# Two self-attentions: softmax sums from a column of ones in the values, and the causal mask of the first added by TensorE

### What is the reference?

```python
def _L0_attn_ref(x, wq, bq, wk, bk, wv, bv, wo, bo):      # T = 64 tokens, HD = 32
    q, k, v = proj(wq, bq), proj(wk, bk), proj(wv, bv)
    scores = jnp.einsum('bhqd,bhkd->bhqk', q, k) * scale
    mask = jnp.triu(jnp.full((t, t), NEG, jnp.float32), k=1)
    attn = jax.nn.softmax(scores + mask, axis=-1)
    out = jnp.einsum('bhqk,bhkd->bhqd', attn, v)
    return out.transpose(0, 2, 1, 3).reshape(b, t, d) @ wo + bo

def _L1_attn_ref(x, W_qkv, b_qkv, W_out, b_out):          # blocks of L = 64, no mask
    q, k, v = jnp.split(x @ W_qkv.T + b_qkv, 3, axis=-1)
    attn = jax.nn.softmax(jnp.einsum('bhnld,bhnmd->bhnlm', qb, kb), axis=-1)
    out = jnp.einsum('bhnlm,bhnmd->bhnld', attn, vb)
    return out @ W_out.T + b_out
```

### What was edited?

In the first self-attention, each score region of 64 x 64 is now opened by a product of the identity with the causal mask (64 rows of contraction, bf16), and the three score products (32 rows of contraction) are added to it. VectorE's branch for n = 0 is gone: both attentions now take the maxima straight from PSUM and write the differences bank by bank. The high half of the values gets 34 columns for each head, 32 values and a one in the 33rd, so that the products with the values carry the sum of the weights as a 33rd column; VectorE's sum over the weights is gone, and it inverts that column, 8 numbers for each row and bank, after the product instead. ScalarE's and VectorE's copies of the values keep their sizes and get other strides; ScalarE writes the ones once for each half and attention.

```diff
-        vb = home_halves(16, 4, "p (b g e) -> p b g e", b=8, g=8)
+        vb_hi = home(16, 4.25, BF16, "p (b g e) -> p b g e", b=8, g=8)
+        vb_lo = [[carve(big, 32 * h + 20.25 + b / 2, 0.5, BF16, "p (g e) -> p g e", g=8) if b < 7 else
+                  carve(spare, h / 2, 0.5, BF16, "p (g e) -> p g e", g=8) for b in range(8)] for h in range(2)]
...
@@ TensorE, scores @@
                     for o, m, b2 in parts:
                         t0 = u * P + b2 * S
                         q, k = (cut(hd[h], lambda y: y[32 * r:32 * r + 32, m, t0:t0 + S]) for hd in (qh, kh))
-                        pe.matmul(o, q[0], k[0], start=True, stop=False)
+                        if n == 0:
+                            pe.matmul(o, identb[0:S, 0:S], causal[0:S, :], start=True, stop=False)
+                        pe.matmul(o, q[0], k[0], start=n != 0, stop=False)
                         pe.matmul(o, q[0], k[1], start=False, stop=False)
                         ins = pe.matmul(o, q[1], k[0], start=False, stop=True)
...
@@ TensorE, soft @@
-                        bank = open_bank(key, h)[:, 0:256].rearrange("p (j r d) -> p j r d", j=2, r=4)
+                        bank = open_bank(key, h)[:, 0:8 * (AD + 1)].rearrange("p (j r d) -> p j r d", j=2, r=4)
...
-                                    ins = product(bank[64 * b2:64 * b2 + 64, j, r],
-                                                  [(cut(pT, lambda y: y[rows_, u % 2, 4 * j + r, b2 * S:(b2 + 1) * S]),
-                                                    cut(vb[h], lambda y: y[rows_, 2 * u + b2, 4 * j + r, :]))])
+                                    o, g = bank[64 * b2:64 * b2 + 64, j, r], 4 * j + r
+                                    ph, pl = (y[rows_, u % 2, g, b2 * S:(b2 + 1) * S] for y in pT)
+                                    v1 = vb_hi[h][rows_, 2 * u + b2, g, 0:AD + 1]
+                                    pe.matmul(o, ph, v1, start=True, stop=False)
+                                    pe.matmul(o[:, 0:AD], ph, vb_lo[h][2 * u + b2][rows_, g, :], start=False, stop=False)
+                                    ins = pe.matmul(o, pl, v1, start=False, stop=True)
...
@@ ScalarE @@
+                    if u == 0:
+                        act.activation(vb_hi[h][:, :, :, AD], ones[:, 0:64].rearrange("p (b g) -> p b g", b=8), ACT.Copy)
...
@@ VectorE, weigh @@
-                if n == 0:
-                    for r in range(4):
-                        key = "s", n, h, u, r
-                        produced(dve, key)
-                        dve.tensor_tensor(prob[:, u % 2, r], raw[:, r], causal[:].unsqueeze(1).to_broadcast([P, 4, S]), ALU.add)\
-                            .then_inc(freed_of(key), 1)
-                    for r in range(4):
-                        evacuated(dve, ("s", n, h, u, r))
-                    flat = prob[:, u % 2].rearrange("p r m s -> p (r m) s")
-                    c.link(dve.tensor_reduce(s_max[:, u % 2], flat, AX.X, ALU.max))
-                    dve.tensor_tensor(flat, flat, s_max[:, u % 2].unsqueeze(2).to_broadcast([P, AH, S]), ALU.subtract).then_inc(p_max, 1)
-                    return
...
@@ VectorE, soft @@
-                    dve.wait_ge(p_exp, (2 * n + h) * HT + u + 1)
-                    c.link(dve.reduce_sum(s_sum[:, u % 2], prob[:, u % 2].rearrange("p r m s -> p (r m) s"), AX.X))
-                    c.link(dve.reciprocal(s_sum[:, u % 2], s_sum[:, u % 2]))
...
+                    for m in range(2):
+                        bank = produced(dve, ("o", n, h, u, m))[:, 0:8 * (AD + 1)].rearrange("p (j r d) -> p j r d", j=2, r=4)
+                        raw.append(bank[:, :, :, 0:AD])
+                        dve.reciprocal(inverse[:, m], bank[:, :, :, AD]).then_inc(sum_inverse, 1)
+                    for m in range(2):
+                        dve.wait_ge(sum_inverse, 2 * turned_sums + m + 1)
+                        dve.tensor_tensor(obuf[:, u % 2].rearrange("p (j m r d) -> p j m r d", j=2, m=2, r=4)[:, :, m], raw[m],
+                                          inverse[:, m].unsqueeze(3).to_broadcast([P, 2, 4, AD]), ALU.mult)\
+                            .then_inc(freed_of(("o", n, h, u, m)), 1)
```

More of the change, by code:

```diff
@@ L292, in build @@
         block_used = sem("block_used")
-        p_max, p_exp, bv_ready, x_mixed = map(sem, ("p_max", "p_exp", "bv_ready", "x_mixed"))
+        p_exp, bv_ready, x_mixed, sum_inverse = map(sem, ("p_exp", "bv_ready", "x_mixed", "sum_inverse"))
         om_ready, mix_a, mix_b, mix_hi, mix_lo = map(sem, ("om_ready", "mix_a", "mix_b", "mix_hi", "mix_lo"))
@@ L1771, in heads @@
                     key = "v", n, h, u
-                    bank = produced(act, key).rearrange("p (j m e) -> p j m e", j=2, m=2)
+                    bank = produced(act, key).rearrange("p (j m r e) -> p j m r e", j=2, m=2, r=4)
+                    if u == 0:
+                        act.activation(vb_hi[h][:, :, :, AD], ones[:, 0:64].rearrange("p (b g) -> p b g", b=8), ACT.Copy)
                     for b2 in range(2):
                         for m in range(2):
-                            ins = act.activation(vb[h][0][64 * m:64 * m + 64, 2 * u + b2].rearrange("p (j r) e -> p j (r e)", j=2),
-                                                 bank[64 * b2:64 * b2 + 64, :, m, :], ACT.Copy)
+                            ins = act.activation(vb_hi[h][64 * m:64 * m + 64, 2 * u + b2, :, 0:AD].rearrange("p (j r) e -> p j r e", j=2),
+                                                 bank[64 * b2:64 * b2 + 64, :, m], ACT.Copy)
                     ins.then_inc(hi_of(key), 1)
@@ L1780, in exp @@
             def exp(n, h, u):
-                if n == 0:
-                    act.wait_ge(p_max, h * HT + u + 1)
-                else:
-                    for r in range(4):
-                        evacuated(act, ("s", n, h, u, r))
+                for r in range(4):
+                    evacuated(act, ("s", n, h, u, r))
                 p = prob[:, u % 2].rearrange("p r m s -> p (r m s)")
@@ L2572, in heads @@
                     key = "v", n, h, u
-                    bank = hi_made(dve, key).rearrange("p (j m e) -> p j m e", j=2, m=2)
+                    bank = hi_made(dve, key).rearrange("p (j m r e) -> p j m r e", j=2, m=2, r=4)
                     for b2 in range(2):
                         for m in range(2):
-                            hi, lo = (x[64 * m:64 * m + 64, 2 * u + b2].rearrange("p (j r) e -> p j (r e)", j=2) for x in vb[h])
-                            ins = dve.tensor_tensor(lo, bank[64 * b2:64 * b2 + 64, :, m, :], hi, ALU.subtract)
+                            rows_, b = slice(64 * m, 64 * m + 64), 2 * u + b2
+                            hi, lo = (x.rearrange("p (j r) e -> p j r e", j=2)
+                                      for x in (vb_hi[h][rows_, b, :, 0:AD], vb_lo[h][b][rows_]))
+                            ins = dve.tensor_tensor(lo, bank[64 * b2:64 * b2 + 64, :, m], hi, ALU.subtract)
                     ins.then_inc(freed_of(key), 1)
@@ L2628, in soft @@
                     yield
+                    inverse = s_sum[:, u % 2, 0:16].rearrange("p (m j r) -> p m j r", m=2, j=2)
+                    turned_sums = (2 * n + h) * HT + u
+                    raw = []
                     for m in range(2):
[L2630 to L2634, removed]
+                        bank = produced(dve, ("o", n, h, u, m))[:, 0:8 * (AD + 1)].rearrange("p (j r d) -> p j r d", j=2, r=4)
[6 more added lines that the diff above has]
+                            .then_inc(freed_of(("o", n, h, u, m)), 1)
                     yield
```

### What did one profiled run look like?

How to read it: one execution, slowest core, us unless ns; L and a number is a source line. 1 busy time by engine, 2 the same in 40 slices (tenths; PEclk the granted TensorE clock), 3 DMA queues, 4 the chain that set the end, 5 groups by cost and what they waited for, 6 DMA issues and landing times.

```text
span 1388.1 us, 29043 instructions
## 1 busy us (share of the span) xinstructions
PE 1264.1 (91%) x11394; PEld 732.2 (53%) x11502; DVE 879.8 (63%) x2053; ACT 583.4 (42%) x1165; POOL 385.6 (28%) x328
## 2 busy tenths in 40 slices
PE   6878899999999999999988979998998998799998
PEld 3346677788544444444454554444445555565553
DVE  6869999988432222004667784869895666666751
ACT  3547899999432222220323252422222423242520
POOL 3001100000243233221142110533430089994300
PEclk9989999999999999999999989999999997789999
DMA  7214453210254236752113110443440001110001
GB/s 218 80 55 122 124 169 112 83 53 26 62 124 102 76 91 145 221 134 76 46 18 92 33 47 0 124 105 89 117 121 1 0 33 60 58 39 1 1 24 38
DMA packets 73926, 108.30 MB, mean 78 GB/s; under 512 B 14920, under 2 KB 31816, under 8 KB 73800
## 3 DMA queue, kind: packets, MB, share of 16 engines
q1 hardware_dynamic: 49288, 74.73, 17.2%
q0 software_dynamic: 18816, 23.07, 9.4%
q10 hardware_dynamic: 5696, 8.76, 2.0%
HBM read 121.22 MB, written 2.10 MB: 89 GB/s over the span
## 4 chain that ended last, share of the span: by engine, by line
PE 67%; DVE 24%; issue 4%; ACT 3%; DMA 2%; DVEq 0%; SPq 0%; ACTq 0%
PE psum L675 41%; PE psum L1027 7%; PE psum L1351 4%; PE psum L684 3%; PE psum L913 2%; DVE stats L2150 2%; DVE big L2366 2%; DVE big L2360 2%; PE psum L1039 1%; DMA ybuf<-in_ctx_dram 1%; PE psum L888 1%; PE psum L690 1%; DVE big L2118 1%; PE psum L1339 1%; PE psum L906 1%
## 5 line engine op out<-in xcount | busy, mean ns | idle before, releaser
L675 PE MATMUL psum<-y_mem,ring_hi 128*128 128x512 bf16 x867 | 265.1, 385 | 11.6 <-DVE y_mem L2088 4.1
L3146 POOL TENSOR_TENSOR ring_lo<-stage,ring_hi 128x512 bf16<-128x512 f32 x128 | 152.0, 1212 | 192.5 <-DMA ring_hi<-in_L_xattn_Wff_dram 76.3
L675 PE MATMUL psum<-ring_hi,y_mem 128*128 128x512 bf16 x551 | 165.1, 385 | 5.9 <-DVE ring_lo L2703 3.3
L675 PE MATMUL psum<-y_mem,ring_lo 128*128 128x512 bf16 x440 | 169.5, 385 | 0.3
L675 PEld LDWEIGHTS psum<-y_mem,ring_hi 128*128 (+1 forms) x896 | 87.2, 99 | 112.2 <-issue 9.2
L1473 ACT ACTIVATE big<-psum 100x512 bf16<-100x512 f32 (+3 forms) x208 | 109.7, 560 | 26.4 <-PE psum L684 20.3
L675 PE MATMUL psum<-ring_lo,y_mem 128*128 128x512 bf16 x347 | 115.3, 384 | 3.6 <-issue 1.7
L3141 POOL DMA_DIRECT2D ring_hi<-in_L_xattn_Wff_dram x12 | 9.6, 799 | 347.0 <-DVE big L2385 307.2
L2474 DVE TENSOR_TENSOR side<-psum,ybuf 128x512 f32<-128x512 f32 x32 | 22.1, 692 | 117.0 <-ACT ybuf L1718 117.0
L675 PEld LDWEIGHTS psum<-ring_hi,y_mem 128*128 128x128 bf16 x576 | 56.8, 99 | 72.1 <-issue 7.9
L2366 DVE TENSOR_TENSOR big<-psum,big 100x512 bf16<-100x512 f32 x128 | 87.0, 680 | 9.0 <-ACT big L1473 8.4
(11 more groups left out here) (291 smaller groups left out, 2801.3 us busy)
## 6 DMA issues: line engine op xcount, KB each, us to landing
big<-in_ctx_dram SPq DMA_DIRECT2D x64, 200.0 KB
stage<-in_L_xattn_Wff_dram SPq DMA_DIRECT2D x12, 1024.0 KB, 5.3
ybuf<-in_ctx_dram SPq DMA_DIRECT2D x50, 200.0 KB
ring_hi<-in_L_xattn_Wff_dram POOLq DMA_DIRECT2D x12, 512.0 KB, 7.4
ybuf<-in_L_ffn_W_fc_dram ACTq DMA_DIRECT2D x16, 256.0 KB, 3.7
ybuf<-in_L_ffn_W_proj_dram ACTq DMA_DIRECT2D x16, 256.0 KB, 4.2
stage<-in_L_ffn_W_fc_dram SPq DMA_DIRECT2D x4, 1024.0 KB, 5.1
stage<-in_L_ffn_W_proj_dram SPq DMA_DIRECT2D x4, 1024.0 KB, 5.4
```

Source lines behind the costliest of these rows:

```text
L675: ins = pe.matmul(bank, l, r, start=n == 0, stop=n == len(passes) - 1)
L3146: ins = pool.tensor_tensor(lo[:, k], src[:, k], hi[:, k], ALU.subtract)
```

### How long did it take before?

| What | Value |
|---|---|
| Time, median of 3 runs (lowest to highest) | 1395.33 us (1394.85 to 1398.56) |
| Span of the profiled execution | 1388.1 us |
| TensorE (PE) busy | 1264.1 us, 91% |
| VectorE (DVE) busy | 879.8 us, 63% |
| ScalarE (ACT) busy | 583.4 us, 42% |
| Chain that ended last, by engine | PE 67%, DVE 24%, issue 4%, ACT 3%, DMA 2% |
| First self-attention's scores (trace) | 701.8 us to about 812 us of the span |
| Second self-attention's last scores (trace) | 1226.0 us |

### What did the forecast say?

TensorE and VectorE were taken to bound the first self-attention together. About 78 us more on TensorE, less waits and some 13 us of VectorE's gain, left about 55 us slower: 1450 us, range 1395 to 1475.

### Faster or slower?

The kernel now needs 6.9% more time.

The changed kernel takes 1489.57 us (1489.27 to 1494.24) against 1395.41 us: 1.0695 times the time before, 95% interval 1.0671 to 1.072. The profiled execution has a span of 1487.6 us against 1388.1 us. The two spans differ by 99.5 us and the two times by 94.2 us, so a difference between stretches of these two traces can be off by some 5 us.

A forecast was written before the change was run, and what follows sets the result against it.

The forecast's parts named there:

- VectorE would lose about 26 us of work, half of it on the chain, 13 us of gain: VectorE, both attentions: about 2.3 us a tile saved in the first, 1 us in the second; perhaps half on the chain.
- a change of depth costs about 0.15 us and a region 0.35 us: First attention's scores on TensorE: switching between 64-row and 32-row products costs about 0.15 us, 64 changes a tile.
- gap of 0.17 us: Trace before: last 64-row product with the values to first 32-row score, 0.17 us, where neighbours are 15 ns apart.
- a tile's scores would take 11 us, and eight tiles 78 us more: First attention on TensorE: a tile's scores take 11 us instead of 1.3, eight tiles about 78 us more.
- some of it would fall into waits, and VectorE's gain come off, so that 55 us remained: Of TensorE's 78 us, some falls into waits and 13 us or so of VectorE's gain come off: about 55 us slower.
- it could end at 1386 us if the gap was one of waits for banks: Rival: 32 masks cost about 0.4 us a tile, half VectorE's gain comes through; faster by over 0.3% had chance 0.22.

### Why the direction was right and the size too small

The measured outcome, 1489.57 us against 1395.41 us, comes from TensorE's alternation between two depths of product in the first attention's scores. The 64-row mask product opened each of 32 regions a tile, with three 32-row score products behind it; from the mask to the first score passed 0.15 us, from the last score to the next mask 0.12 us, where products of one depth had followed each other every 13 ns. With the same products in another order (the eight masks of a bank, then its 24 scores: 8 changes of depth a tile instead of 64) the kernel took 1396.09 us, so 93.5 us of the loss went with the order alone. The Trainium skill (TensorEngine Tiling (Array Packing), Key Properties) states that a change of tiling mode drains TensorE; these starts agree.

- **That VectorE would lose about 26 us of work, half of it on the chain, 13 us of gain.** Too much. The column of ones alone, with the mask left on VectorE, took 1390.18 us, 4.8 us less than before. The move of the mask gained nothing: with the masks on TensorE and few changes of depth the kernel took 1396.09 us, and with mask products as deep as the scores, and so no change inside a tile's scores, 1402.47 us, both more than with the mask on VectorE. In these two, eight tiles with 1.2 to 1.6 us more of products each put 10 to 13 us on TensorE, and from 700 to 830 us VectorE waited 14.6 and 13.6 us for the scores, where it waited 0.8 us with the mask on its own side.
- **That a change of depth costs about 0.15 us and a region 0.35 us.** Right, from a single gap of 0.17 us in the trace before: from mask to score took 0.15 us and back 0.12 us, and a region 0.35 us, at the granted clock 1.00.
- **That a tile's scores would take 11 us, and eight tiles 78 us more.** Too little, since this held only at the full clock. Between 2.4 and 5.7 us into each tile's scores the granted clock fell from 1.00 to 0.50 (2.4 to 1.2 GHz), and a region then took 0.48 us. The eight tiles' scores went from 10.46 to 109.5 us, 99.0 us more. At 0.35 us the 256 regions would have taken about 90 us, so some 20 us of this are the lower clock's.
- **That some of it would fall into waits, and VectorE's gain come off, so that 55 us remained.** This is the step that failed most. From the first scores of the first attention to those of the second, the stretch grew by 102.4 us (409.6 to 512.0): 99.0 us in the scores themselves, 7.3 us between the scores of neighbouring tiles (84.8 to 92.1 us), and 3.9 us less behind the last tile's. VectorE waited 98.4 us for the last score products of the eight tiles. No part of the scores' growth shows as taken in by waits: in the trace after, TensorE starts nothing else between the first and the last product of a tile's scores, no projection of the other half either.
- **That it could end at 1386 us if the gap was one of waits for banks.** The gap of 0.17 us was the change of depth, as the order of the products shows: with the same products and the masks of a bank in a row, 93.5 us of the loss were gone.

The predicted 1450 us was 40 us short: about 20 us for the clock, and about 18 us more because 23 us were taken off (78 to 55) for waits and for VectorE's gain, of which some 5 us came, all in the second attention's stretch as far as the starts of the scores show. The prediction had no term for the clock.

What stays open: why the kernel with two mask products of 32 rows is 6 us slower than the one with the masks in a row, though its scores take less time a tile where nothing stands between their banks (2.5 to 2.6 against 2.85 us). The traces do not hold this difference: the profiled execution of the slower kernel is its fastest of four, 1396.89 us, and that of the other its slowest of ten, 1399.85 us.

### What carries over to other kernels?

Before small products are put between others, compare the depth and width of their tiles in the trace's rows, and count the changes: here each cost some ten neighbours' worth of time, and the cure was to do all of one shape and then all of the other. Work moved to another engine is a gain only if that engine has time to spare in the same stretch; here TensorE had none to spare, as VectorE's waits of some 14 us for the scores show. And what an engine with a fixed order of work does longer in the middle of a chain is not hidden by the waits of the others: subtract nothing for overlap unless a row shows the other work that would run meanwhile.

### What did the runs show of the hardware beyond what was expected?

- TensorE's granted clock fell to 0.50 while the 64 and 32-row products alternated, and the profile counted the engine as busy for 11.74 of 11.74 us at that clock. It stayed at 0.50 past the scores, through a projection whose products then followed each other every 0.43 us in place of 0.215 us (from 743 to 748 us), and was back at 1.00 from 750 us on:

```profile
743.07 0.63 PE L677 MATMUL psum<-y_mem,ring_hi 128*128 128x512 bf16 x1 [0.33 <-issue]
743.50 0.63 PE L677 MATMUL psum<-y_mem,ring_lo 128*128 128x512 bf16 x1
```

So the work behind the scores paid for the lower clock as well. A full share of busy time does not tell that the clock will hold.
- A change of depth took longer at the lower clock: 0.19 us from mask to first score at 0.50, 0.15 us at 1.00.
- It is the depth that counts, and not the partitions that the products read: in one tile's scores of the kernel before, the products pass through four groups of 32 partitions at one depth and one width, and from 757.73 to 758.98 us no two neighbouring starts lie more than 28 ns apart.
